# The first attention chunk of a fused attention and expert kernel in three-part values, with later attention steps

**Profiler page.** One profiled execution on the slowest core, in us unless ns is written; L12 is line 12 of the kernel. 1 busy time (PEld: TensorE's weight loads), 2 busy tenths in 40 slices (PEclk: granted clock), 3 DMA queues, 4 the chain that ended last, 5 costly groups with the idle time before them and its releaser, 6 DMA issues.

```text
span 391.7 us, 5669 instructions
## 1 busy us (share of the span) xinstructions
PE 344.9 (88%) x1911; PEld 182.7 (47%) x1911; DVE 302.2 (77%) x513; ACT 235.9 (60%) x428; POOL 222.1 (57%) x216
## 2 busy tenths in 40 slices
PE   8599952687888889799979998999999989999994
PEld 6489630342444434344535453445554544444441
DVE  7973474699999999789748878777789877777773
ACT  4624232565966976446957945469788455666661
POOL 6140240246794694546993976447749455565552
PEclk9955555788999999999999999999999999999999
DMA  3990001100000110000000100000000000000000
GB/s 85 341 347 20 1 0 34 47 1 1 0 3 5 38 41 2 0 2 28 1 2 23 42 18 0 1 29 0 2 1 3 0 2 8 20 2 0 3 0 27
DMA packets 13713, 11.51 MB, mean 29 GB/s; under 512 B 2674, under 2 KB 11636, under 8 KB 13684
## 3 DMA queue, kind: packets, MB, share of 16 engines
q1 hardware_dynamic: 13684, 11.15, 9.5%
HBM read 7.74 MB, written 1.05 MB: 22 GB/s over the span
## 4 chain that ended last, share of the span: by engine, by line
PE 35%; POOL 10%; issue 4%; DVE 2%; ACT 2%; POOLq 0%; DVEq 0%; ACTq 0%
PE ps L1048 11%; PE ps L1050 10%; PE ps L1049 10%; POOL hl L350 6%; POOL p_lo L305 2%; PE ps L944 1%; ACT sg L510 1%; DVE gated L787 1%; ACT hh L516 1%; POOL xn L288 1%; DVE yT L821 1%; PE ps L900 0%; ACT q_op L433 0%; PE ps L949 0%; DVE h L793 0%
## 5 line engine op out<-in xcount | busy, mean ns | idle before, releaser
L350 POOL TENSOR_TENSOR hl<-h,hh 128x512 f16<-128x512 f32 x128 | 149.4, 1168 | 129.2 <-ACT hh L516 128.6
L510 ACT ACTIVATE sg<-ps,fac 128x512 f32<-128x512 f32 x128 | 87.7, 685 | 88.1 <-PE ps L1050 87.3
L787 DVE SCALAR_TENSOR_TENSOR gated<-sg,ps 128x512 f32<-128x512 f32 x128 | 87.5, 683 | 43.3 <-ACT sg L510 42.9
L1048 PE MATMUL ps<-xh,w 128*128 128x512 f16 x256 | 99.1, 387 | 16.7 <-DVE q_lo L610 5.3
L1049 PE MATMUL ps<-xl,w 128*128 128x512 f16 x256 | 98.9, 386 | 0.0
L1050 PE MATMUL ps<-xh,w 128*128 128x512 f16 x256 | 98.7, 386 | 0.0
L793 DVE SCALAR_TENSOR_TENSOR h<-ps,gated 128x512 f32<-128x512 f32 x128 | 88.6, 692 | 11.7
L516 ACT CAST hh<-h 128x512 f16<-128x512 f32 x128 | 78.3, 612 | 14.7 <-DVE h L793 14.3
L1048 PE MATMUL ps<-hh,w 128*128 128x512 f16 x128 | 49.3, 385 | 3.7 <-ACT yA L522 1.4
L1048 PEld LDWEIGHTS ps<-xh,w 128*128 128x128 f16 x256 | 25.3, 99 | 53.3 <-issue 9.5
L1050 PE MATMUL ps<-hh,w 128*128 128x512 f16 x128 | 49.0, 383 | 0.0
(11 more groups left out here) (129 smaller groups left out, 387.1 us busy)
## 6 DMA issues: line engine op xcount, KB each, us to landing
w<-in_L_ffn_Wg SPq DMA_DIRECT2D x4, 512.0 KB, 8.4
w<-in_L_ffn_Wu SPq DMA_DIRECT2D x4, 512.0 KB, 8.6
w<-in_L_ffn_Wd SPq DMA_DIRECT2D x4, 512.0 KB, 8.9
q_op<-q_hi SPq DMA_DIRECT2D x48, 32.0 KB, 1.9
out_rows<-y_sb SPq DMA_DIRECT2D x4, 256.0 KB, 2.1
x_sb<-in_x SPq DMA_DIRECT2D x3, 256.0 KB, 7.2
q_op<-q_lo SPq DMA_DIRECT2D x24, 32.0 KB, 1.9
x_sb<-in_x SPq DMA_DIRECT2D x2, 128.0 KB, 2.3
```

What stands on the lines that cost most here:

```text
L350: pool.tensor_tensor(hl[i % 4][:, :], h32[:, i % 4, :], hh[i % 4][:, :], ALU.subtract).then_inc(s_hl, 1)
L510: nc.scalar.activation(sg[i % 2][:, :], ps[:, u % 2, :], ACT.Tanh, scale=fac[:, i % UN // FT // EA, 0:1]).then_inc(s_sg, 1)
L787: nc.vector.scalar_tensor_tensor(out=gated[i % 2][:, :], in0=sg[i % 2][:, :], scalar=1.0, in1=ps[:, u % 2, :], op0=ALU.add, op1=ALU.mult). ...
L1048: nc.tensor.matmul(dst, w16[:, m, e, cols], hi, start=start, stop=False)
```

**Timings so far.**

| what | before |
|---|---|
| time, median of 3 runs | 391.27 us (391.03 to 392.57) |
| profiled execution, its own time | 393.49 us |
| its span | 391.7 us |
| PE busy | 344.9 us (88%) |
| DVE busy | 302.2 us (77%) |
| ACT busy | 235.9 us (60%) |
| POOL busy | 222.1 us (57%) |

**Reference program.**

```python
def xattn(q, k, v, Wq, bq, Wk, bk, Wv, bv, Wo, bo):
    qh, kh, vh = heads(q @ Wq + bq), heads(k @ Wk + bk), heads(v @ Wv + bv)   # 16 heads of 8
    attn = softmax(einsum('bhqd,bhkd->bhqk', qh, kh) / sqrt(8))
    return concat(einsum('bhqk,bhkd->bhqd', attn, vh)) @ Wo + bo

def ffn(x, Wg, Wu, Wd):                                # 8 experts, 128 -> 512 -> 128
    return sum(silu(x @ Wg[e]) * (x @ Wu[e]) @ Wd[e] for e in range(8))

x = x + xattn(layernorm(x), ctx, ctx, ...)
x = x + ffn(layernorm(x), Wg, Wu, Wd)
```

**Change tried.** The first chunk's values take the same form as the others': values of all batches are computed at once, GpSimd splits them into three parts, and the first two batches' probabilities are split in two, so that the 64-matmul form with a full reciprocal serves all batches. Small matmuls whose result nobody reads are put in before some waits of TensorE (warm). The norm rows of the second chunk move from GpSimd to ScalarE. The maxima of the weights, their factors and the query's low part move forward on VectorE. In the units, the first batch's steps start at unit 3 instead of 0, scores and shifted scores take turns between two banks, and the norm rows, transposes and queries of the chunk after next move back by nine or ten units. The gate keeps its tanh, and each exponential stays a step of its own.

```diff
-        v_first = sb("v_first", [P, CB, PAIRS, VC])
-        v_part = [sb(f"v_part{n}", [P, B - CB, PAIRS, 32], BF16) for n in range(3)]
+        v_part = [sb(f"v_part{n}", [P, B, PAIRS, 32], BF16) for n in range(3)]
...
-        O_BANK = 7
-        X2_BANK = X0_BANK + (O_BANK,) * (B - CB)
-        OFF = (0, 9)
+        S_BANK = (SC_BANK, 7)
+        P_BANK = (SH_BANK, SC_BANK)
+        O_BANK = (7, 4) + (7,) * (B - CB)
+        X2_BANK = (7, 4) + (SC_BANK, 7) * (NC - 1)
+        OFF = (3, 9)
...
+            def value_block(tile, j, a, c0):
+                return tile[LK * j:LK * j + LK, :, :, :].rearrange("p b (g a) c -> p (b g) a c", a=2)[:, :, a, c0:c0 + DH]
+
+            for j in range(2):
+                pool.wait_ge(s_vsb, j + 1)
+                for a in range(2):
+                    n, c0 = 2 * j + a, 16 * a + DH * j
+                    if n > 0:
+                        pool.wait_ge(s_v3, n)
+                    pool.tensor_copy(value_block(v_part[0], j, a, c0), value_block(v_sb, j, a, 0)).then_inc(s_v1, 1)
+                    pool.wait_ge(s_v1, n + 1)
+                    pool.tensor_tensor(value_block(v_res, j, a, 0), value_block(v_sb, j, a, 0), value_block(v_part[0], j, a, c0), ALU.subtract).then_inc(s_vr, 1)
+                    pool.wait_ge(s_vr, n + 1)
+                    pool.tensor_copy(value_block(v_part[1], j, a, c0), value_block(v_res, j, a, 0)).then_inc(s_v2, 1)
+                    pool.wait_ge(s_v2, n + 1)
+                    pool.tensor_tensor(value_block(v_part[2], j, a, c0), value_block(v_res, j, a, 0), value_block(v_part[1], j, a, c0),
+                                       ALU.subtract).then_inc(s_v3, 1)
+            pool.wait_ge(s_v3, 4)
+            for r in range(R):
+                prob_low(0, r)
             add_bo(0)
             root(4, 8, 3)
-            for t in range(4):
-                norm_rows(1, t)
+            for r in range(R):
+                prob_low(1, r)
             root2(0)
+            root2(1)
             pool.wait_ge(s_kl, R)
             pool.wait_ge(s_mask, 2)
-            for h in range(2):
-                key_operand(2, h)
+            for b in range(CB, 2 * CB):
+                for h in range(2):
+                    key_operand(b, h)
             add_bo(1)
-            root2(1)
-            for h in range(2):
-                key_operand(3, h)
 
             def attention(b, s):
...
-                        if k == 6:
+                        if k == 16:
                             root(4 * c + 8, 4 * c + 12, c + 4)
-                        if 7 <= k < 11:
-                            norm_rows(c + 2, k - 7)
-                        if k == 12:
+                        if 17 <= k < 21:
+                            norm_rows(c + 2, k - 17)
+                        if k == 23:
                             add_bo(c + 2)
...
-            def first_values(j):
+            def values_copy(j):
...
+                nc.scalar.copy(v_sb[half, :, :, :].rearrange("p b r d -> p (b r) d"),
+                               ps[half, V0_BANK:V0_BANK + 2, :].rearrange("p n (r c) -> p (n r) c", c=2 * DH)[:, :, DH * j:DH * j + DH]).then_inc(s_vsb, 1)
...
+            def second_rows(t):
...
+                nc.scalar.activation(xn[:, t, :], x_sb[:, 4 + t, :], ACT.Identity, scale=rstd[:, 4 + t:5 + t], bias=shift1[:, t:t + 1]).then_inc(s_xn, 1)
...
                 exps(0, r, SH0_BANK[0][r])
+                high_part(0, r)
             for r in range(R):
                 shift_rows(1, r, MT0_BANK)
-            exps(1, 0, SH0_BANK[1][0])
-            exps(1, 1, SH0_BANK[1][1])
-            out_T(0)
-            exps(1, 2, SH0_BANK[1][2])
-            exps(1, 3, SH0_BANK[1][3])
+            for r in range(R):
+                exps(1, r, SH0_BANK[1][r])
+                high_part(1, r)
             for r in range(R):
                 key_high(r)
-            out_T(1)
+            for t in range(4):
+                second_rows(t)
             rows_high(0)
-            act.wait_ge(s_v_ps, 2)
-            act.wait_ge(s_vz, 3)
-            for j in range(2):
-                for a in range(2):
-                    value_high(j, a)
             rows_T(1)
             query_high(1)
...
+            def norm_out(b):
+                dve.wait_ge(s_o_ps, b + 1)
+                nc.vector.reciprocal(r_sum[:, :], ps[:, O_BANK[b], LQ:2 * LQ]).then_inc(s_rs, 1)
                 dve.wait_ge(s_rs, b + 1)
-                if b > 0:
...
-            first_norm_out(0)
+            second_shift()
+            norm_out(0)
             weights_max(2)
             residual(0)
             norm2(0)
+            weights_max(3)
             rows2(0)
-            first_norm_out(1)
...
+            weights_top(0)
             for r in range(R):
                 key_low(r)
             residual(1)
             norm2(1)
             rows_low(0)
...
+            weights_top_all(0)
             rows2(1)
-            weights_top_all(0)
-            dve.wait_ge(s_v1, 4)
-            for j in range(2):
-                for a in range(2):
-                    value_residue(j, a)
+            query_low(1)
             factors(0)
             dve.wait_ge(s_fac, 1)
             for m in range(2):
                 weight_low(m, 0)
             rows_low(1)
-            query_low(1)
             weight_low(2, 0)
...
-                    if c == 0 and k in (4, 5, 6, 7):
-                        dve.wait_ge(s_v2, 4)
-                        value_last(k % 4 // 2, k % 2)
-                    if c == 0 and k in (1, 3, 5, 7):
-                        weights_max(EA + k // 2)
+                    if c == 0 and k in (1, 2, 4, 5):
...
+            pe.wait_ge(s_wv, 32)
+            for b in range(B):
+                mm = nc.tensor.matmul(ps[:, V0_BANK + b // 4, D * (b % 4):D * (b % 4) + D], ctxT[:, b, :, :].rearrange("p m k -> p (m k)"),
+                                      wv_sb[:, :], start=True, stop=True)
+            mm.then_inc(s_v_ps, 1)
             pe.wait_ge(s_kl0, 1)
-            for r in range(R):
...
+            warm(4, K0_BANK)
+            pe.wait_ge(s_kop[0], J)
+            for r in range(R):
+                if r == 1:
+                    pe.wait_ge(s_vsb, 2)
                 pe.wait_ge(s_ql, r + 1)
                 scores(0, r, S0_BANK[0][r])
+            pe.wait_ge(s_ql, R)
             pe.wait_ge(s_xnT, 2)
-            pe.wait_ge(s_fv0, 2)
             for r in range(R):
                 first_queries(1, r)
+            pe.wait_ge(s_nm, 1)
+            warm(8, SH0_BANK[0][0])
             pe.wait_ge(s_nm, 2)
             maxima_T(0, MT0_BANK)
             pe.wait_ge(s_kop[1], J)
             for r in range(R):
                 pe.wait_ge(s_ql, R + r + 1)
                 scores(1, r, S0_BANK[1][r])
...
+            for r in range(R):
                 pe.wait_ge(s_nmT, r + 1)
+                if r >= 2:
+                    pe.wait_ge(s_p, r - 1)
                 shifted(0, r, SH0_BANK[0][r])
-            for r in range(R):
-                first_values(0, r)
-                if r + 2 < R:
-                    pe.wait_ge(s_nmT, r + 3)
-                    shifted(0, r + 2, SH0_BANK[0][r + 2])
+            warm(4, O_BANK[0])
             maxima_T(1, MT0_BANK)
...
+            pe.wait_ge(s_v3, 4)
+            warm(8, O_BANK[0])
+            values(0)
+            for r in range(R):
                 pe.wait_ge(s_nmT, R + r + 1)
+                if r >= 2:
+                    pe.wait_ge(s_p, R + r - 1)
                 shifted(1, r, SH0_BANK[1][r])
...
-            for r in range(R):
-                first_values(1, r)
-                if r + 2 < R:
-                    pe.wait_ge(s_nmT, R + r + 3)
-                    shifted(1, r + 2, SH0_BANK[1][r + 2])
-                if r == 1:
-                    pe.wait_ge(s_wo, 16)
-                    first_project(0)
-            for r in range(3):
+            for r in range(R):
                 keys(r)
...
-            pe.wait_ge(s_kl, 1)
-            keys(3)
+            warm(4, O_BANK[1])
+            pe.wait_ge(s_wo, 16)
+            project(0)
+            warm(8, O_BANK[1])
             rows2_T(0)
-            first_project(1)
-            for b in range(CB, B):
-                mm = value_rows(b, VR_BANK + (b - CB) // 4, D * ((b - CB) % 4))
-            mm.then_inc(s_v_ps, 1)
-            pe.wait_ge(s_kl, R)
+            values(1)
             rows_T(1)
             queries(1)
+            project(1)
+            pe.wait_ge(s_kl, 1)
             weights_top_T(0)
+            weights_top_spread(0)
+            pe.wait_ge(s_kl, R)
+            warm(8, 0)
             rows2_T(1)
-            weights_top_spread(0)
-            pe.wait_ge(s_vr, 4)
+            warm(8, 0)
             pe.wait_ge(s_qcl, 1)
...
                 if 9 <= s < 13:
-                    pe.wait_ge(s_p, n_exp(b, s - 9) - 1)
-                    shifted(b, s - 9, SH_BANK)
+                    pe.wait_ge(s_p, n_exp(b, s - 9) - (2 if s > 10 else 1))
```

(162 more changed lines are left out.)

111 lines of the change are left out of this document (27 added, 84 removed).

**Estimate beforehand.** The prediction took the serial chain to the first expert matmul and a VectorE-bound first chunk as setting the time, later chunks as bound by TensorE: 391.3 - 7 - 6.2 - 1.5 = 376.6, say 376.5 us, range 368 to 385.

**After the run.** Run time went up by 1.6%.

The changed kernel takes 398.77 us (median of 4 runs, 394.79 to 400.88) against 391.15 us before: ratio 1.0163, interval 1.0095 to 1.0231. The changed kernel is slower by 1.6%, where 376.5 us (368 to 385) had been forecast. Run a second time on another occasion it took 398.32 us, ratio 1.0199 (1.0162 to 1.0237). The profiled execution after took 397.59 us and has a span of 395.8 us, 4.1 us more than the span of before; that of the second occasion has 398.9 us.

What follows compares the result with a forecast made beforehand.

Steps and rivals of the forecast that it cites:

- 7 us of front: Ahead of the experts: the first expert matmul would come near 54 us instead of 61.1 us, 7 us earlier.
- 6.2 us of transfer wait: First chunk: scores starting three steps later would cover the 6.2 us that TensorE stands for the query DMA.
- 1.5 us of VectorE work: First chunk, bound by VectorE: it would lose about 1.5 us of value work besides the wait, no more.
- the later chunks: Chunks after the first: bound by TensorE, with no change expected.
- the norm rows would meet the second batch's low parts on GpSimd: Later chunks: norm rows meet the second batch's low parts on GpSimd instead of the first's; no time was added.
- 3 us less on VectorE: Front: residues off VectorE, maxima and factors moved forward; 3 us less there, towards a first expert matmul near 54 us.
- about 3 us less behind the weight factors: Front: about 3 us less behind the factors, which came last before the first expert matmul.
- That residual: Front: the second batch's residual, at 48.1 us before, would stay near 46 to 48 us.
- The added low parts and reciprocals: Front: eight low parts on GpSimd, 9.5 us together, and two full reciprocals of 1.75 us, estimated to run beside first scores.
- The rival that the prediction named: Front: GpSimd value operations over a microsecond each, 16 in series, put the first matmul near 68 us; chance of slower 0.05.
- The rival's second half: Second and third chunk: GpSimd would hold up each by 5 us, with the slow value chain giving 400 us.

**Why the prediction was wrong.**

The prediction summed 391.3 us less 7 us of front, 6.2 us of transfer wait and 1.5 us of VectorE work, and took the later chunks as bound by TensorE and unchanged. Measured were 398.8 and, again, 398.3 us. In the profiled execution the span grew by 4.1 us instead of falling by 14.7, and these 18.8 us come from the second chunk (6.8), the front (6.6), the first chunk (2.7), the third (2.5) and the last (0.2).

**Main cause of the slowdown: the second chunk of rows, taken as unchanged, lost 6.8 us.** It took 86.3 us instead of 79.4 us, 18.3 us instead of 10.4 us in its units 24 to 27. The change put the norm rows (the first normalisation of the chunk after next), their root and the added bias into units 16 to 23, where GpSimd also has the low parts of the second batch's probabilities and the key operands for the batches two on. There the two VectorE operations that normalise the first batch's rows, 0.59 us elsewhere in the same trace, took 5.76 us: they were held until the fifth of five GpSimd operations without a gap was done. TensorE stood 4.35 us for them and then ran 5.3 us at a mean granted clock of 0.57. With the norm rows, their root and the bias alone put back to units 5 to 12 this chunk took 80.1 us and the kernel 393.15 us; with the normalisation alone moved to ScalarE 81.7 us and 393.46 us; with both, 81.3 us. So it is one loss, and it ends with either its cause or its victim removed.

The step that failed is the sentence that the later chunks are bound by TensorE "and I expect nothing there". It did name that the norm rows would meet the second batch's low parts on GpSimd, but priced the meeting at nothing, TensorE being the limit there; with the rows held on VectorE, TensorE itself stood. The hold had a trace beforehand: in the kernel before the same pair took 2.24 us at 219.5 us. Its size had none. GpSimd had no gap around that pair either (217.6 to 231.5 us), nor around the pair's 2.17 us with the norm rows put back, and in both each operation waited behind one of GpSimd's. That the move of the norm rows, with their root and bias, turns one into five is shown; which of them does it, and how, is open.

The Trainium skill, "SBUF — State Buffer", section "Who interferes with whom", says that VectorE shares one pair of ports with GpSimd, that `tensor_scalar` is among the VectorE operations that can take it, and that whoever issues first has the pair for its whole instruction while the other blocks fully. This trace agrees that a `tensor_scalar` is held (5.76 us against 0.59 us), and at 53.4 us that the hold ends behind one GpSimd operation (1.05 and 1.08 us). At 220.4 us it did not end with the first GpSimd operation, as that sentence would have it, but only behind the fifth in a row; here the measurement decides.

**The front: -7 us were expected, -0.4 us came.** The terms named for the 7 us, 3 us less on VectorE and about 3 us less behind the weight factors, come to 6 us. The mechanism that was named, maxima and factors earlier and residues off VectorE, was mostly undone by the order of the new front. TensorE does the eight key matmuls (5.3 us from 33.8 us on, at a granted clock of 0.50) ahead of the first projection; VectorE does 1.75 us of maxima ahead of the first batch's rows and 2.0 us of key low parts ahead of the second residual. That residual, forecast at 46 to 48 us, came at 51.2 us. With the same work in another order the first gate (the tanh of unit 0) came 4.1 us earlier (58.1 against 62.2 us) and the kernel took 393.67 us. So the order, which the prediction did not follow, accounts for 4.1 of the missing 6.6 us, though the front of one and the same code differs by up to 2.4 us between executions. The added low parts and reciprocals, which it did price, are in both orders; whether they hold the other 2.5 us is not shown. Nor is what the small matmuls whose result nobody reads are worth: with them the front's mean granted clock was 0.82 instead of 0.65, and no run left them out.

**The transfer wait: -6.2 us were expected and came.** The score matmul that had stood 6.2 us had no idle time in front of it, and at the end of the eighth unit the changed kernel was 6.9 us ahead, 0.4 us of it from the front. The first chunk as a whole gained 5.0 us in one profiled execution and 3.0 us in another, not the 7.7 us of the wait and the VectorE work together. Its units 4 to 7 took 16.2 us against 12.3 us, in which TensorE stood 2.8 us for a row maximum of VectorE, which had two weight maxima of 1.75 us each in front of it, and then had a clock of 0.50 from 74.6 to 80.0 us. Its units 20 to 27 took 24.9 us against 21.2 us. Both are read from the trace; no run was made to take them away.

**The third chunk lost 2.5 us, in all runs 2.5 to 3.3 us.** TensorE was busy 74.4 of its 78.0 us, against 73.9 of 75.5 us before, so about 2 us of the loss is idle time. In the trace ScalarE's first high part of the second batch's probabilities stands 3.2 us until the first batch's value matmuls are done, since they share one buffer and the batches are six units apart instead of nine; VectorE's gate then stands 4.5 us for GpSimd. That this stand makes up the loss is argued only: the four units with it took 12.5 us against 11.7 us before, and no run gave the second batch a buffer of its own.

The rival that the prediction named, value parts of over a microsecond on GpSimd, did not occur: they took 0.39 and 0.66 us each, and the last ended at 22.4 us, before the first probabilities were there to be split. The value matmuls then began at 28.1 us, after 2.1 us of standing for GpSimd's low parts of those probabilities. The rival's second half, GpSimd holding up the second and third chunk, was right in kind for the second, but was tied to a condition that it did not need.

**What to carry to other kernels.**

Price a move of work to another step by what its engine has to do in those few steps, and by who else can be held there, not by its share of the span: an engine at 57% can be full for ten microseconds. A full stretch alone cost little here; what cost most of the 6.8 us is an operation of another engine held through it. Look for such operations: a duration several times the shortest of its own line, in the trace of before, marks them, though it did not tell how long the hold would become. An operation moved or added in a front costs what stands behind it in its engine's order, so follow each engine's list, at the clock that the rows show, up to the last wait.

**What was not expected of the hardware.**

A `TENSOR_SCALAR` pair of 128x128 f32 on VectorE took 0.59 us by itself. While GpSimd worked without a gap it mostly took 1.6 to 2.3 us, each of its two operations behind one of GpSimd's, but 5.76 us at 220.4 us: there the first operation did not get in between the GpSimd operations and ended 0.1 us after the fifth in a row. A second execution of the same kernel gave 5.75 us at the same place, and so did the kernel with the front in another order, so this is no chance. In the front, too, one `TENSOR_SCALAR` of 128x256 f32 took 2.41 us at 8.7 us, against 0.33 us for the shortest of its line, while five fills of GpSimd ended. What decides between one and five is open. Operations of VectorE with one operand in PSUM were not stretched: the 128 gates of the whole run, which read PSUM, took 673 to 690 ns each.
